# One inverse for the recurrence's denominator and the receptance gate in a two-layer transformer's token mixing

### Which function is being tuned?

```python
def step(carry, kv_t):                       # over the 256 tokens of a sequence
    aa, bb, pp = carry
    kt, vt = kv_t
    ww = U + kt
    p = jnp.maximum(pp, ww)
    e1, e2 = jnp.exp(pp - p), jnp.exp(ww - p)
    y = (e1 * aa + e2 * vt) / (e1 * bb + e2)
    ww2 = pp + w
    p2 = jnp.maximum(ww2, kt)
    e1b, e2b = jnp.exp(ww2 - p2), jnp.exp(kt - p2)
    return ((e1b * aa + e2b * vt, e1b * bb + e2b, p2), y)
...
rwkv = jax.nn.sigmoid(R) * wkv               # wkv: the y of all tokens; R = xr @ Wr.T
output = jnp.einsum('btc,dc->btd', rwkv, Wo)
```

### Which lines change?

The sigmoid is written as 1 / (1 + exp(-r)). VectorE multiplies 1 + exp(-r) into the denominator of y, and one inverse exp(-ln x), with the one refinement step that was there, serves both. So that exp(-r) stays finite, r is first raised to at least -38 by a Relu with a bias. Per chunk, ScalarE's gate goes from four operations (Abs, Exp, Ln, Exp) to two (Relu, Exp); on VectorE the last product falls away, and the product is formed with its sign turned, which the residual addition takes back by subtracting. The inverse now waits for the denominator with the gate in it (`den_ready`). In ScalarE's order the gate of chunk 1 moves from behind the second of two table loads to ahead of the first, and that of chunk 2 ahead of a layer norm. VectorE's gate of chunk 1 goes ahead of a running maximum. In the last chunk the total is split: denominator and gate first, then the numerator, whose end now gives `totals`.

```diff
--- before.py
+++ after.py
 
-    def add(self, c, y, added):
+    def add(self, c, y, added, op=ALU.add):
         x = self.x_res[:, c * CW:(c + 1) * CW]
-        self.nc.vector.tensor_tensor(x, x, y, ALU.add).then_inc(added, 1)
+        self.nc.vector.tensor_tensor(x, x, y, op).then_inc(added, 1)
 
     def add_ffn(self, dve, c, bank):
...
             def project_r(c):
                 if c:
-                    pe.wait_ge(rw_ready, c)
+                    pe.wait_ge(gate_exp, 2 * c)
                 project("r", c, r_bank).then_inc(r_done, 1)
 
...
 
             def invert(c):
 
-                act.wait_ge(totals, c + 1)
+                act.wait_ge(den_ready, c + 1)
                 if c:
                     act.wait_ge(scaled_ready, c)
...
 
                 act.wait_ge(r_done, c + 1)
                 if c:
-                    act.wait_ge(log_gate, c)
-                nc.scalar.activation(soft[:, :], r_bank[:, :], ACT.Abs).then_inc(gate_part, 1)
-                act.wait_ge(gate_part, 3 * c + 1)
-                nc.scalar.activation(soft[:, :], soft[:, :], ACT.Exp, scale=-1.0).then_inc(gate_part, 1)
-                act.wait_ge(gate_part, 3 * c + 2)
-                nc.scalar.activation(soft[:, :], soft[:, :], ACT.Ln, bias=1.0).then_inc(gate_part, 1)
-
-            def open_gate(c):
-                act.wait_ge(log_gate, c + 1)
-                nc.scalar.activation(r_bank[:, :], r_bank[:, :], ACT.Exp).then_inc(gated, 1)
+                    act.wait_ge(den_ready, c)
+                nc.scalar.activation(soft[:, :], r_bank[:, :], ACT.Relu, bias=floor[:, :]).then_inc(gate_exp, 1)
+                act.wait_ge(gate_exp, 2 * c + 1)
+                nc.scalar.activation(soft[:, :], soft[:, :], ACT.Exp, scale=-1.0, bias=floor[:, :]).then_inc(gate_exp, 1)
 
             def exp_logits(r):
...
             gate(0)
             ahead.normalize_f(act, 3)
             invert(0)
-            open_gate(0)
             ahead.copy_f(act, 3, xt[:, :])
             weigh(1, 0)
             weigh(1, 1)
 
             seeds(0)
+            gate(1)
             ahead.silu_of(act, 3, 0, g_bank[:, :])
             ahead.silu_of(act, 3, 1, xt[:, :])
             ahead.normalize_w(act, 2)
             ahead.silu_of(act, 3, 2, g_bank[:, :])
             ahead.copy_w(act, 2, xt[:, :])
             nc.scalar.preload_act_table_set("natural_log_exp_and_others")
-            gate(1)
             act.wait_ge(centred, 2)
             nc.scalar.copy(rwc[:, :], g_bank[:, 0:EXPERTS]).then_inc(rwc_ready, 1)
             nc.scalar.copy(moe.b1[:, :], g_bank[:, 2 * P:2 * P + EXPERTS * KB]).then_inc(rwc_ready, 1)
             copy_m(0)
             invert(1)
-            open_gate(1)
             weigh(2, 0)
             weigh(2, 1)
             normalize_m(0)
...
             ahead.normalize_w(act, 3)
             ahead.copy_w(act, 3, xt[:, :])
             exp_logits(0)
+            gate(2)
             normalize_m(1)
-            gate(2)
             invert(2)
-            open_gate(2)
             weigh(3, 0)
             weigh(3, 1)
 
...
                     if n == 0 and between:
                         between()
 
+            def last_total(c):
+
+                dve.wait_ge(e_ready, 4 * c + 4)
+                dve.wait_ge(sums_ready, 2 * c + 2)
+                link(tt(past[:, 1, :, :], sums[:, 1, :, 0:T], full(e1), ALU.mult))
+                link(tt(total_of[:, 1, :, :], past[:, 1, :, :], e2, ALU.add))
+                gate(c)
+                tt(here[:, 0, :, :], e2, by_batch(v_bank), ALU.mult).then_inc(v_used, 1)
+                link(tt(past[:, 0, :, :], sums[:, 0, :, 0:T], full(e1), ALU.mult))
+                dve.wait_ge(v_used, c + 1)
+                tt(total_of[:, 0, :, :], past[:, 0, :, :], here[:, 0, :, :], ALU.add).then_inc(totals, 1)
+
             def total(c):
 
                 dve.wait_ge(e_ready, 4 * c + 4)
...
 
             def gate(c):
 
-                dve.wait_ge(gate_part, 3 * c + 3)
-                stt(r_bank[:, :], r_bank[:, :], 0.0, soft[:, :], ALU.min, ALU.subtract).then_inc(log_gate, 1)
+                dve.wait_ge(gate_exp, 2 * c + 2)
+                if c < LAST:
+                    dve.wait_ge(totals, c + 1)
+                stt(total_of[:, 1, :, :], by_batch(soft), 1.0, total_of[:, 1, :, :], ALU.add, ALU.mult).then_inc(den_ready, 1)
 
             def finish(c):
 
...
                 tt(scaled[:, :, :, :], total_of[:, :, :, :], inv_den[:, :, :].unsqueeze(1).to_broadcast([P, 2, NB, T]),
                    ALU.mult).then_inc(scaled_ready, 1)
                 dve.wait_ge(scaled_ready, c + 1)
-                link(stt(full(q), scaled[:, 1, :, :], -2.0, scaled[:, 0, :, :], ALU.add, ALU.mult))
-                dve.wait_ge(gated, c + 1)
                 if c:
                     dve.wait_ge(out_done, c)
-                stt(full(rw), full(q), -1.0, by_batch(r_bank), ALU.mult, ALU.mult).then_inc(rw_ready, 1)
+                stt(full(minus_rw), scaled[:, 1, :, :], -2.0, scaled[:, 0, :, :], ALU.add, ALU.mult).then_inc(rw_ready, 1)
 
             def shape_of(r):
                 return [P, ROUTED[r][1] - ROUTED[r][0], EXPERTS]
...
             ahead.hidden(dve, 3, 0, u_bank[:, :])
             ahead.hidden(dve, 3, 1, yf_bank[:, :])
             ahead.hidden(dve, 3, 2, yw_bank[:, :])
+            gate(1)
             running_max(2)
-            gate(1)
             finish(1)
             add_ffn(3)
             add_output(1)
 
-            dve.wait_ge(consts, 13)
+            dve.wait_ge(consts, 14)
             states(2, lambda: inverse_deviations(1))
             weigh_logits(0)
             weigh_logits(1)
...
             add_output(2)
 
             states(3, lambda: inverse_deviations(2))
-            total(3)
-            gate(3)
+            last_total(3)
             finish(3)
             weigh_logits(2)
             add_output(3)

...
```

More of the change, by code:

```diff
@@ L862 @@
 MIN_P = -1e38
+GATE_FLOOR = 38.0
 MIX = ("k", "v", "r")
@@ L1193, in mid_phase @@
         u = [sb(f"u{i}", seq) for i in range(4)]
-        e1b, e2b, e1, ev, inv_den, q, rw = (sb(n, seq) for n in ("e1b", "e2b", "e1", "ev", "inv_den", "q", "rw"))
+        e1b, e2b, e1, ev, inv_den, minus_rw = (sb(n, seq) for n in ("e1b", "e2b", "e1", "ev", "inv_den", "minus_rw"))
         soft = sb("soft", [P, CW])
@@ L1215, in mid_phase @@
         seed, eps = sb("seed", [P, 10 * TPC]), sb("eps", [P, 1])
+        floor = sb("floor", [P, 1])
         xt, g_bank, u_bank, yf_bank, v_bank, r_bank, yw_bank, d_bank = (
@@ L1246, in mid_phase @@
         u_ready, e_ready = sem("u_ready"), sem("e_ready")
-        gate_part, log_gate, gated = sem("gate_part"), sem("log_gate"), sem("gated")
+        gate_exp, den_ready = sem("gate_exp"), sem("den_ready")
         log_ready, inv_ready, scaled_ready, rw_ready, out_done, xw_added = (
@@ L1279, in _ @@
             own = moe.rows[1:1 + TOKENS, :].rearrange("(p a) d -> p a d", p=P)
-            sp.wait_ge(consts, 13)
+            sp.wait_ge(consts, 14)
             for c in range(CHUNKS):
@@ L1291, in _ @@
             g.memset(eps[:, :], LN_EPS).then_inc(consts, 1)
+            g.memset(floor[:, :], GATE_FLOOR).then_inc(consts, 1)
             g.memset(pp[:, :, 0:1], MIN_P).then_inc(consts, 1)
@@ L1305, in _ @@
             g.tensor_copy(rows[:, :, TOKEN], tokens[:, :]).then_inc(consts, 1)
-            pool.wait_ge(consts, 13)
+            pool.wait_ge(consts, 14)
             def weigh_tokens(r):
@@ L1396, in output @@
                 for a in range(TPC):
-                    done = mm(yw_bank[:, a * P:(a + 1) * P], flat(rw)[:, a * P:(a + 1) * P], w["o"][:, :], start=True, stop=True)
+                    done = mm(yw_bank[:, a * P:(a + 1) * P], flat(minus_rw)[:, a * P:(a + 1) * P], w["o"][:, :], start=True, stop=True)
                 done.then_inc(out_done, 1)
             def centre():
-                pe.wait_ge(consts, 13)
+                pe.wait_ge(consts, 14)
                 pe.wait_ge(ahead.silu_ready, HB * CHUNKS)
@@ L1593, in _ @@
             nc.scalar.preload_act_table_set("natural_log_exp_and_others")
-            act.wait_ge(consts, 3)
+            act.wait_ge(consts, 4)
             weigh(0, 0)
@@ L1641, in _ @@
             invert(3)
-            open_gate(3)
             copy_m(3)
@@ L1661, in add_output @@
                 dve.wait_ge(out_done, c + 1)
-                ahead.add(c, yw_bank[:, :], xw_added)
+                ahead.add(c, yw_bank[:, :], xw_added, ALU.subtract)
                 dve.wait_ge(xw_added, c + 1)
@@ L1796, in sources @@
                 tt(source[:, :], yf_bank[:, 0:SLOT_TILES], beyond[:, :], ALU.subtract).then_inc(source_ready, 1)
-            dve.wait_ge(consts, 3)
+            dve.wait_ge(consts, 4)
             running_max(0)
```

### What did one profiled run look like?

One profiled execution on the slowest core, in us unless ns is written; L12 is line 12 of the kernel. 1 busy time (PEld: TensorE's weight loads), 2 busy tenths in 40 slices (PEclk: granted clock), 3 DMA queues, 4 the chain that ended last, 5 costly groups with the idle time before them and its releaser, 6 DMA issues.

```text
span 409.3 us, 6888 instructions
## 1 busy us (share of the span) xinstructions
PE 352.8 (86%) x2435; PEld 218.8 (53%) x2435; DVE 281.7 (69%) x675; ACT 234.2 (57%) x417; POOL 179.6 (44%) x337
## 2 busy tenths in 40 slices
PE   6959999899999999999888989797886687999940
PEld 3434545466574755747464756363633353788830
DVE  4795776775958579485985377789887964455633
ACT  2767787858759497585537334959756540333310
POOL 4002736647183562897561402500029004777750
PEclk8789999999999999999999999999997667999995
DMA  8500000000000000000000001900010001354346
GB/s 226 132 2 0 2 0 2 2 0 2 2 0 2 2 0 2 2 2 0 2 2 0 1 2 29 339 16 1 2 56 0 0 24 50 105 155 143 113 136 210
DMA packets 18035, 18.07 MB, mean 44 GB/s; under 512 B 2937, under 2 KB 14234, under 8 KB 17746
## 3 DMA queue, kind: packets, MB, share of 16 engines
q1 hardware_dynamic: 14930, 12.91, 10.5%
q0 software_dynamic: 1440, 2.90, 2.7%
q10 hardware_dynamic: 1632, 1.84, 1.3%
HBM read 12.12 MB, written 5.62 MB: 43 GB/s over the span
## 4 chain that ended last, share of the span: by engine, by line
PE 59%; DVE 16%; ACT 12%; issue 5%; DMA 4%; POOL 3%; POOLq 0%; ACTq 0%; DVEq 0%
PE at_av L258 9%; PE at_sim L241 8%; PE at_misc L278 6%; PE mo_y L2026 5%; PE at_misc L207 5%; PE mo_h L2014 4%; PE at_misc L202 3%; DVE at_attn L615 3%; PE at_misc L222 3%; ACT at_attn L462 2%; PE at_misc L271 1%; ACT at_sq_v L440 1%; PE mi_yf L1059 1%; PE at_sim L1059 1%; DVE ah_lm_stats L1121 1%
## 5 line engine op out<-in xcount | busy, mean ns | idle before, releaser
L615 DVE TENSOR_TENSOR at_attn<-at_sim,at_attn 128x1024 f32<-128x1024 f32 x64 | 75.3, 1218 | 41.7 <-ACT at_attn L462 41.4
L462 ACT ACTIVATE at_attn<-at_sim 128x1024 f32<-128x1024 f32 x64 | 62.2, 1029 | 36.6 <-PE at_sim L241 36.2
L258 PE MATMUL at_av<-at_attn,at_v_raw 128*64 128x256 f32 x512 | 63.9, 393 | 0.4 <-DVE at_v_raw L606 0.4
L766 POOL TENSOR_TENSOR at_osq<-at_ob 128x512 f32<-128x512 f32 x32 | 35.1, 1100 | 66.0 <-ACT at_ob L470 65.3
L258 PEld LDWEIGHTS at_av<-at_attn,at_v_raw 128*64 128x64 f32 x512 | 34.6, 139 | 24.9 <-issue 8.0
L241 PE MATMUL at_sim<-at_q,at_k 32*128 32x256 f32 x512 | 39.9, 402 | 4.9 <-DVE at_attn L615 4.9
L2065 ACT ACTIVATE mo_hT<-mo_h,mo_b 128x320 f32<-128x320 f32 x32 | 16.2, 527 | 37.4 <-PE mo_h L2014 23.3
L207 PE MATMUL at_misc<-at_w_kv,at_xnT 128*128 128x512 f32 x64 | 34.1, 633 | 2.4 <-ACT at_sq_v L440 2.2
L241 PEld LDWEIGHTS at_sim<-at_q,at_k 32*128 32x128 f32 x512 | 24.6, 184 | 19.1 <-issue 9.3
L278 PE MATMUL at_misc<-at_w_out,at_ob 128*128 128x128 f32 x256 | 30.1, 276 | 0.0
L278 PEld LDWEIGHTS at_misc<-at_w_out,at_ob 128*128 128x128 f32 x256 | 29.3, 192 | 1.2 <-issue 1.2
(11 more groups left out here) (307 smaller groups left out, 688.2 us busy)
## 6 DMA issues: line engine op xcount, KB each, us to landing
mo_w<-in_L_ffn_w SPq DMA_DIRECT2D x16, 256.0 KB, 3.0
mo_answers<-mo_zero SPq DMA_DIRECT2D x2, 1024.0 KB, 9.3
mo_got<-mo_answers SPq DMA_DIRECT2D x6, 256.0 KB, 4.0
mo_rows<-ro_rows SPq DMA_DIRECT2D x4, 276.0 KB, 2.2
at_w_kv<-in_L_attn_Wkv ACTq DMA_DIRECT2D x1, 640.0 KB, 4.9
x_res<-in_L_attn_tokens SPq DMA_DIRECT2D x2, 256.0 KB, 6.3
at_w_out<-in_L_attn_Wout SPq DMA_DIRECT2D x1, 512.0 KB, 9.3
mo_b<-in_L_ffn_b SPq DMA_DIRECT2D x1, 512.0 KB, 5.2
```

The source lines that it names most:

```text
L258: last = mm(av[e * DV:(e + 1) * DV, half * T:(half + 1) * T], v_raw[b % 2][:, j, h * DV:(h + 1) * DV], attn[(2 * Q + half) % 4][:, e, j, : ...
L462: nc.scalar.activation(attn[n % 4][:, :, :, :].rearrange("p e j t -> p e (j t)"), sim[half][:, :, :], ACT.Relu).then_inc(relu_ready, 1)
L615: v.tensor_tensor(r, sim[half][:, :, :], r, ALU.mult).then_inc(attn_ready, 1)
L766: g.tensor_tensor(osq[b % 2][:, 2 * n:2 * n + 2, :], o, o, ALU.mult).then_inc(osq_ready, 1)
```

### What were the times without the change?

| | before |
|---|---|
| time, median of 3 runs | 411.88 us (409.53 to 414.63) |
| profiled execution, span | 409.3 us |
| TensorE matmul busy | 352.8 us (86%) |
| VectorE busy | 281.7 us (69%) |
| ScalarE busy | 234.2 us (57%) |
| GpSimd busy | 179.6 us (44%) |
| mean granted TensorE clock | 0.943 |

### What was expected?

No engine was taken as full; a chain changing engine every microsecond or two sets the end. Chunk terms 0 + 1.2 - 0.6 + 0.4 gave +1.0 us, from 411.9 to 412.9 us, range 409.8 to 416.0.

### Faster or slower?

The edit cost 0.62% of the run time.

The changed kernel takes 413.96 us (median of 18 runs, 409.22 to 418.44), the kernel before, run beside it, 409.81 us (median of 18, 407.79 to 415.81). The ratio is 1.0062 with a 95% interval of 1.0035 to 1.0089: about 2.5 us slower, between 1.4 and 3.6. The ratio leaves out the runs that lie more than 1.5% above the fastest of their kernel (six of the changed kernel's 18), the medians don't, so their difference (4.15 us) is larger. The run that was profiled was the fastest of the 18; its span of 407.2 us says nothing of the change, only its stretches do. Each run also has a mean granted clock. This one had 0.955, only one other of the 18 came near it (0.952, 409.99 us), and the 16 others had 0.935 to 0.944 and took 413.03 us or more.

A forecast was written before the change was run, and what follows sets the result against it.

The forecast's parts named there:

- Chunk 0: First chunk: ScalarE's earlier start against the inverse waiting for VectorE's gate product, TensorE's copy behind it; counted as zero.
- Chunk 1: ScalarE's gate, two operations at 0.60 us each, now ahead of the first table load, delays everything behind it: +1.2 us.
- Chunk 2: Second product leaves the chain (-0.69 us); inverse starts one product later, mostly hidden under the running maximum: -0.6 us.
- Last chunk: Chunk 3: VectorE's path 1.4 us shorter, but fillers signalled 0.6 us later hold the output projection: +0.4 us.
- The sum: Whole kernel: 0 + 1.2 - 0.6 + 0.4 = +1.0 us, so 411.9 becomes 412.9 us.
- The way to a faster kernel: Slack absorbs chunk 1's delay, last chunk's clock is up, fillers end early: about 409.9 us; no separate chance given.
- The way to a slower kernel: Longer TensorE gap in chunk 1 drops its clock, costing some 3 us; no separate chance given.

### Why the prediction had the direction and undersized the change

The change made the kernel slower by a ratio of 1.0062 (1.0035 to 1.0089), about 2.5 us on 409.8. The main cause is the two changes of order that came with the new arithmetic: ScalarE's gate of chunk 1 (two operations) ahead of a table load behind which TensorE waits for ScalarE, and in the last chunk a later signal to the filler matmuls (their result is read by nobody) that stand ahead of the output projection. With both put right and the new arithmetic kept, the kernel took 410.86 us, a ratio to the kernel before of 0.9995 (0.9963 to 1.0027); the changed kernel in the same series had 1.0065 (1.0017 to 1.0114). Each put right alone gave 1.0050 (1.0014 to 1.0086) for the gate and 1.0038 (1.0003 to 1.0073) for the fillers: the times show the two together, and each by itself only the traces show. The smaller work (8 ScalarE operations and 4.0 us less of it in the traces) bought no time that could be measured.

Point by point:

- **Chunk 0, forecast: no change.** The traces have 17.41 us before and 17.56 to 17.66 us in the kernels with the change. The inverse now waits for VectorE's product of gate and denominator, and the copy that TensorE needs stands behind the inverse in ScalarE's order; TensorE waits 0.37 us for it. Both were named in the forecast and priced at nothing, which was 0.2 us too low.
- **Chunk 1, forecast: +1.2 us for the gate ahead of the first table load.** Measured from the residual addition to the key projection of the next chunk: 9.90 us before, 11.23 to 11.27 in the changed kernel, 9.91 and 9.95 with the gate back behind the second load. The mechanism held (though TensorE's transposes, 0.63 us, stand in the chain that the forecast gave to ScalarE alone), and the size was 1.3: the operations took 0.67 and 0.72 us and not 0.60 each. The forecast took the old Abs (0.60) as the price of both. The Exp took 0.63 us when it was given no bias and 0.72 us now that it reads one from a tile. The Trainium skill, "ScalarE: Activation LUTs", section "What ACT_TABLE_LOAD costs", says that each pointer operand of one value per partition adds about 93 ns to an activation; the traces agree, with 0.09 us.
- **Chunk 2, forecast: -0.6 us.** From total to output projection it was 5.86 us before and 5.48 after, -0.4. The inverse starts one VectorE product later; after that product it runs for two times 0.63 us, and the running maximum beside it is no longer long enough to hide it whole: VectorE waits 0.18 us. The size was off by 0.2.
- **Last chunk, forecast: +0.4 us, with the filler matmuls in VectorE's place as what the projection waits for.** The wait was right, its sizes were not. From the last scans to the projection it was 8.32 us before, 8.72 and 9.07 in two traces of the changed kernel. VectorE was ready 1.2 us ahead of the projection (its last product ended at 324.97, the projection started at 326.20), and the fillers at about half clock were in between. Their signal was forecast 0.6 us later; it came 1.2 later (the fillers started 4.30 us behind the last scans before, 5.49 and 5.50 after). Only because they ran faster in the first trace (3.39 us at a granted clock of 0.55, against 3.78 at 0.50) did the result come out at the +0.4 that was forecast, and that was luck; in the second trace they took 3.78 us again, and it was +0.75. VectorE's own path was forecast 1.4 us shorter and was 0.8 shorter (the product ready 8.27 us behind the last scans before, 7.49 after): one product of 0.7 us falls away, and what the hidden inverse gives back goes into the gate's product and the split. With the fillers waiting for the denominator alone the distance was 7.55 us, released by VectorE. With the total in one piece it was 8.40 us.
- **The sum, forecast +1.0 us, was too small.** The measured terms (+0.15 or +0.2, +1.3, -0.4, +0.4 to +0.75) come to +1.5 to +1.9 us, which is inside the measured 1.4 to 3.6; the forecast's +1.0 is not. The terms of chunks 0, 1 and 2 were each too low by 0.1 to 0.2 us and that of the last chunk by up to 0.35, none of them too high. The forecast put the removed work at about 7 us; in the profile it was 4.0 on ScalarE and 1.3 on VectorE. The absolute time of 412.9 us came within 1.1 us of the measured 413.96 by luck: it was added to a median of 411.9 us from three runs, where 18 runs of the same kernel gave 409.8.
- **The way to a faster kernel** (the delay of chunk 1 absorbed later, the clock up again in the last chunk, about -2 us) did not come: the stretch behind chunk 1's delay had the same 8.13 us before and after, so nothing took the delay up, and the clock over the last chunk's fillers was 0.50 to 0.56 in every trace.
- **The way to a slower kernel** (a longer TensorE gap in chunk 1 drops its clock, about 3 us) was named as an extra; neither trace of the changed kernel shows it, another kernel does. In the kernel before with its old, longer gate moved to the new place, TensorE was idle 2.20 us where it had been idle 0.39, the granted clock fell behind that gap to the lower level (1.2 of 2.4 GHz) for some 7 us, the key projection's matmuls took 2.04 and 1.90 us instead of 1.10 and 1.02, and the kernel as a whole was slower by a ratio of 1.0148 (1.0095 to 1.0202), some 6 us for a move of 1.9 us of work. The Trainium skill, "TensorE: Matmul & The Clock Gate", section "What's actually happening", describes the slower level as the default that activity releases. The trace agrees on the release: the clock was back at 1.00 from 289.5 us on, in the middle of dense work.

Open: how much of the 2.5 us is the clock. In chunk 1 the stretch behind the key projection took 8.1 to 8.3 us with the clock up and 9.7 to 9.9 us where it had fallen. It had fallen in three of five traces with the gate ahead of the table load and in one of three with it behind, the kernel with both orders put right, whose gap was 0.39 us. That would fit a gap that makes the fall more likely, but one trace of each kernel doesn't show it. The clocks of the single runs point the same way: in 24 of the changed kernel's 30 runs the mean granted clock was 0.935 to 0.944 and the time 413.0 to 418.6 us, in the six others 0.948 to 0.956 and 409.2 to 412.5 us. Both traces are of the six, so the +1.5 to +1.9 us are the cost with the clock mostly up, and that they fall inside the measured interval may be chance. Where the other 24 lose is not shown. Nor is a low mean clock alone a slow run: with both orders put right it was 0.926 to 0.951, and the time 408.7 to 412.7 us. Open as well is whether the new arithmetic is worth something when nothing is placed badly: the interval of 0.9963 to 1.0027 holds both a gain of 1 us and nothing. And two more new orders, ScalarE's gate of chunk 2 ahead of a layer norm and VectorE's gate of chunk 1 ahead of a running maximum, were not tested alone; both were still in the kernel that came out level with the one before.

### What carries over to other kernels?

Where engines run fixed orders and the chain that ends last hops between them, removing operations gives little by itself: look at what stands between two hand-overs on the chain, and don't move work into such a stretch, however free the engine looks on average; here 1.4 us of ScalarE work moved ahead of a hand-over cost 1.3 us, and the 4.0 us that were removed from the engine gave 0.4 us back in one chunk. When a stage is reordered, follow every semaphore that others read from it: filler matmuls tied to "the stage's last result" became the critical wait once that result was no longer the one that mattered, and tying them to the result that comes first gave 1.2 to 1.5 us back in that stage.

### What did the runs show of the hardware?

- A delay of ScalarE ahead of a hand-over to TensorE can cost more than its length: 1.9 us of moved activations lengthened the two stretches behind by 2.31 + 1.78 us. TensorE's granted clock was 0.76 on the way to the key projection and 0.59 over it; it was 1.00 in both in the kernel before.
- The same pair of filler matmuls took 3.39, 3.48, 3.58 and 3.78 us in the last chunk of different runs, and the output projection behind them 1.05 to 2.08 us, by the granted clock in them: the fillers at 0.55, 0.56, 0.55 and 0.50, the projection at 1.00 for 1.05 us and at 0.53 for 2.08. In a chain this short that spread is as large as the effects that were under test.
- The clock also fell without a longer gap: with TensorE idle only 0.39, 0.92 and 0.88 us between its matmuls ahead of the key projection, as in the kernel before, one trace had a granted clock of 0.63 over the next 3.5 us, where the kernel before had 1.00.
- An Exp of 128x512 took 0.63 us without a bias of its own and 0.72 us with one read from a tile.
